# A gated delta-rule layer with a feed-forward layer on one core: on SP's DMA queue the residual and x of the third next chunk stand ahead of the inverse and the blocks

## The chip, the cores and the metric

One core of a Trainium2 chip runs one program. The metric is the device time of one execution in microseconds, the median of three runs; smaller is better.

## The reference

The input x is 4 sequences of 1024 tokens of 128 values. Two layers follow one another, both with a layer norm in front and a residual behind:

```python
x = x + attn(layernorm(x))
x = x + ffn(layernorm(x))
```

The attention has 16 heads of 64. It projects to q, k, v and a gate z, runs a causal convolution of 4 taps over q, k and v, applies silu, normalizes q and k, and then steps a state S per head through time:

```python
S = S * jnp.exp(gt)[..., None, None]
pred = jnp.einsum('bhk,bhkv->bhv', kt, S)
S = S + jnp.einsum('bhk,bhv->bhkv', kt, (vt - pred) * bt[..., None])
o = jnp.einsum('bhk,bhkv->bhv', qt, S)
```

The outputs are normalized per head, gated with silu(z) and projected back to 128. The feed-forward layer is three products with matrices of +1 and -1 and a relu behind the first two. All is float32.

## The kernel before

**Chunks.** The 1024 time steps are cut into 16 chunks of 64 (`C`). Within a chunk the recurrence is solved as a triangular system: the matrix of gram products is cut into 32 x 32 blocks, the diagonal blocks are inverted by substitution on POOL, and PE does the rest. A chunk has two halves q = 0, 1 of two sequences each (the names end in 0 and 1). `each_chunk` writes the body of chunks 0 and 1 out, then loops five times over two bodies (chunks 2 to 11), then writes out 12 to 15. In a body `m1`, `n1`, `n2`, `n3` are the chunk before and the three after.

**Software pipeline.** One body works on several chunks at once: the end of half 1 of chunk c - 1 (output projection and feed-forward layer), the solution and the state of chunk c, the values (`V0`, `V1`) and gates (`Zp0`, `Zp1`) of c + 1, the convolution, norms and gram products (`G00` to `G11`) of c + 2, and at its end the first two of the eight pairs of convolution tiles of c + 3 (`conv_pair`, L569). Each engine has its own list of this work, written out by hand in a function `chunk`, and goes through it strictly in that order. Semaphores tie the lists together: `is_full(name)` is reached when PE has filled a PSUM tile of that name, `is_empty(name)` when it has been read.

**What stands around the change, by engine.**

- SP (L375 to L404) issues every DMA of a body, all on one queue, and waits in front of each for what that DMA needs. `load_x` (L299) brings 67 columns of normalized x of four sequences into `xc`, which has two buffers by the chunk's parity; x of chunk c + 3 takes the buffer of c + 1, so it waits until the values of c + 1 have been computed (`V1`). `load_residual` (L316) brings the x that is added behind the attention into `x_res`, one buffer, so it waits until the residual add of half 0 has emptied `Wo0`. `put_inverse` (L339) waits for POOL's whole substitution (`subst`) and writes `inverse` to DRAM; `get_inverse` (L343) waits for it to land and reads it back, in another layout, with four DMAs into `V`. `put_blocks` (L325) writes the triangular blocks of c + 2 when DVE has made the last of them (`G11` empty), and `get_blocks` (L335) reads them back for POOL.
- POOL (L504 to L526) scales q, k and v of chunk c, then does the substitution of c + 1 (`substitute`, 31 steps of two instructions) in pieces between the decay of the state, the two gates and the two diagonals of c + 2 (`diagonal`, L445); the last four steps follow the diagonals. The second diagonal waits for DVE's first scan (`cumulate`, L1206).
- DVE's list ends with the residual add of half 0, the scans, the products of the gram tiles, then the first convolution taps of c + 3, the transpose of the inverse and the next taps:

```python
if nxt3:
    conv(n3, 0)
if nxt:
    turn_inverse(n1)
if nxt3:
    conv(n3, 1)
output(at, 0)
```

- PE's list ends with the values of c + 1, the four gram products with the feed-forward layer of half 0 between them, the first convolution pair of c + 3 (which waits for `xc`), the gates of half 0, the second pair (which waits until DVE's taps have freed the two PSUM banks of the first), the last product of the feed-forward layer and the gates of half 1.

Of the kernel before, what the change touches and what calls it, by code (L numbers as in the profile page):

```python
# [32 lines left out]
def step_on(at, n):  # L33

    par = (at.par + n) % 2
    return At(at.c + n, par, at.h + (at.par + n - par) // 2, at.key + n, at.turn)
# [35 lines left out]
def build(nc, x, w_qk, w_v, w_z, w_ba, conv_qk, conv_v, dt_bias, a_log, norm_w, w_o, k0, k1, k2, s0, s1, s2, out):  # L72
# [10 lines left out]
    with ctx:  # L83
# [115 lines left out]
        def is_full(name, at):  # L199
            slot, n = spot(name, at)  # L200
            return full[slot], n + 1

        def is_empty(name, at):
            slot, n = spot(name, at)
            return empty[slot], n + 1
# [42 lines left out]
        def flags(at):  # L248

            if not isinstance(at.turn, int) or not isinstance(at.c, int):  # L250
                return True, True, True, True
            return at.c > 0, at.c + 1 < NC, at.c + 2 < NC, at.c + 3 < NC
# [15 lines left out]
        def _(sp):  # L268
# [30 lines left out]
            def load_x(at):  # L299
                sp.dma_start(xc[:, at.par, :, :], x_dram[:, :, bass.ds(at.c * C, CW)]).then_inc(xc_in[at.par], 16)  # L300

            def load_xz(at):
                sp.dma_start(xz[:], x_dram[:, :, bass.ds(at.c * C + HALO, C)]).then_inc(xz_in, 16)

            def load_decay(at, q):
                for b in range(2):
                    sp.dma_start(decay[BH(b), q, :, :], decay_dram[bass.ds(at.c * NQ + q, 1), b, :, :].rearrange("o h t -> (o h) t")
                                 .partition_broadcast(HD)).then_inc(decay_in[q], 16)

            def load_cum(at, q):  # L310
                for a in range(2):
                    sp.dma_start(cum[BH(a), q, :, :, :].rearrange("p n b t -> p n (b t)"),
                                 cum_dram[bass.ds(at.c * NQ + q, 1), NP * a:NP * a + NP, :].rearrange("o h t -> (o h) t")
                                 .partition_broadcast(HD)).then_inc(cum_in[q], 16)

            def load_residual(at, q):  # L316
                for b in range(2):
                    sp.dma_start(x_res[BH(b), :], x[2 * q + b, bass.ds(at.c * C, C), :]).then_inc(res_in, 16)

            def store(at, q):  # L320
                sp.wait_ge(*is_empty(f"ff{q}", at))
                for b in range(2):
                    sp.dma_start(out[2 * q + b, bass.ds(at.c * C, C), :], o_out[BH(b), :]).then_inc(out_free, 16)

            def put_blocks(at):  # L325
                sp.wait_ge(*is_empty("G11", at))
                sp.sem_inc(settle_sp, 1)
                sp.wait_ge(blocks_in, at.c * 16)
                for b in range(2):
                    sp.dma_start(blocks_dram[0, b].rearrange("n s t -> s n t"),  # L330
                                 Lt_lo[QUAD(b, 0), :, :, :].rearrange("p q h t -> p (q h) t")).then_inc(blocks_out, 16)
                    sp.dma_start(blocks_dram[1, b].rearrange("n s t -> s n t"),
                                 Lt_hi[QUAD(b, 1), at.par, :, :, :].rearrange("p q h t -> p (q h) t")).then_inc(blocks_out, 16)

            def get_blocks(at):  # L335
                sp.wait_ge(blocks_out, at.c * 64 + 64)
                sp.dma_start(blocks[:], blocks_dram.rearrange("k b n s t -> (k b n) s t")).then_inc(blocks_in, 16)

            def put_inverse(at):  # L339
                sp.wait_ge(subst, at.c * SUBST + SUBST)  # L340
                sp.dma_start(inverse_dram.rearrange("k b n s t -> (k b n) s t"), inverse[:]).then_inc(inverse_out, 16)

            def get_inverse(at):  # L343
                if not (isinstance(at.c, int) and at.c == 0):
                    sp.wait_ge(*is_full("Z1", step_on(at, -1)))
                    sp.sem_inc(settle_sp, 1)
                sp.wait_ge(inverse_out, at.c * 16 + 16)
                for b in range(2):
                    for k in range(2):
                        sp.dma_start(V[QUAD(b, k), :, :, BLK * k:BLK * k + BLK].rearrange("p q h t -> p (q h) t"),  # L350
                                     inverse_dram[k, b].rearrange("n s t -> s n t")).then_inc(vt_in, 16)
# [23 lines left out]
            def chunk(at):  # L375
                prev, nxt, nxt2, nxt3 = flags(at)
                m1, n1, n2, n3 = step_on(at, -1), step_on(at, 1), step_on(at, 2), step_on(at, 3)
                if nxt2:
                    for q in range(NQ):
                        load_decay(n2, q)  # L380
                if nxt:
                    sp.wait_ge(*is_full("Zp1", at))
                    load_xz(n1)
                if prev:
                    store(m1, 0)
                    sp.wait_ge(*is_empty("Wo1", m1))
                    load_residual(at, 0)
                if nxt:
                    for q in range(NQ):
                        sp.wait_ge(decayed, at.c * NQ + q + 1)  # L390
                        load_cum(n1, q)
                if prev:
                    store(m1, 1)
                if nxt:
                    put_inverse(n1)
                    get_inverse(n1)
                sp.wait_ge(*is_empty("Wo0", at))
                load_residual(at, 1)
                if nxt3:
                    sp.wait_ge(*is_full("V1", n1))  # L400
                    load_x(n3)
                if nxt2:
                    put_blocks(n2)
                    get_blocks(n2)  # L404

            each_chunk(sp, chunk)
            last = fixed(NC - 1)
            store(last, 0)
# [1017 lines left out]
```

## Time and profile before

| what | us |
|---|---|
| median of 3 runs | 1601.7 (1599.62 to 1603.65) |
| profiled execution | 1600.56 |
| its span, first to last instruction | 1598.8 |
| PE busy | 1283.1 (80%) |
| POOL busy | 1060.7 (66%) |
| DVE busy | 968.1 (61%) |
| ACT busy | 677.7 (42%) |
| DMA, hardware queue | 25.7% of 16 engines |
| mean granted TensorE clock | 0.895 |

Busy shares are means over the span. The chain that ended last follows, from the last instruction backwards, at each step what released it; its shares by engine are PE 52%, issue 12%, DVE 11%, DMA 7%, POOL 7%, ACT 6% and SP's queue 4%. The granted clock is a share of 2.4 GHz: 1.00 is that level and 0.50 is 1.2 GHz; a value between is a stretch that had both.

### The profile page before, as it was taken

Reading aid. Unit: us, or ns where it says so; the run is one execution under the profiler, and the core shown is the slowest. Engines: PE = TensorE matmul, PEld = TensorE weight load, DVE = VectorE, ACT = ScalarE, POOL = GpSimd, SP = SyncE. Lnnn points to the kernel's source line nnn. Section 1 sums busy time; section 2 is a strip of 40 time slices with the busy share of each in tenths; the row PEclk is TensorE's granted clock in tenths of the full one; section 3 lists DMA queues with packets and bytes.
Section 4 is the critical chain, followed back from the end, with each engine's and each line's share of the span. In section 5 each row is a group of like instructions: output and inputs, shape, how many; then the busy total and the mean of one; then the engine's idle time right before and its main releaser. Section 6 shows DMA issues by size and latency. Waiting matters only on the chain.

```text
span 1598.8 us, 51434 instructions
## 1 busy us (share of the span) xinstructions
PE 1283.1 (80%) x21312; PEld 946.1 (59%) x21312; DVE 968.1 (61%) x1797; ACT 677.7 (42%) x1000; POOL 1060.7 (66%) x1244
## 2 busy tenths in 40 slices
PE   1436548888998979888889979897888889899886
PEld 1413337575766666565757666675757576667575
DVE  6444465767585846675575847666675758573331
ACT  1322324454454526363544536362535445453331
POOL 4001757777868676886777686867777787868910
PEclk9656656999999979999999989999999999998997
DMA  7931121222314041414123140404131231403100
GB/s 184 64 67 39 32 60 39 47 75 43 80 27 96 11 88 29 91 32 91 31 46 77 30 94 4 105 18 91 33 75 46 42 80 28 95 12 81 31 8 5
DMA packets 195891, 89.04 MB, mean 56 GB/s; under 512 B 168256, under 2 KB 182848, under 8 KB 195392
## 3 DMA queue, kind: packets, MB, share of 16 engines
q1 hardware_dynamic: 195648, 85.60, 25.7%
q8 instruction: 177, 2.90, 0.8%
q14 instruction: 66, 0.54, 0.1%
HBM read 64.06 MB, written 21.50 MB: 54 GB/s over the span
## 4 chain that ended last, share of the span: by engine, by line
PE 52%; issue 12%; DVE 11%; DMA 7%; POOL 7%; ACT 6%; SPq 4%; POOLq 0%; DVEq 0%; ACTq 0%
PE conv_bank L575 8%; PE pair L583 8%; PE pair L653 5%; PE pair L591 5%; DVE cv L1172 4%; POOL diagw L448 3%; PE pair L676 3%; PE pair L739 3%; POOL inverse L485 3%; DMA inverse_scratch<-inverse 3%; DMA xc<-x_scratch 2%; SPq L350 2%; PE pair L669 2%; PE pair L720 2%; PE pair L687 2%
## 5 line engine op out<-in xcount | busy, mean ns | idle before, releaser
L1172 DVE SCALAR_TENSOR_TENSOR cv<-conv_bank,conv_sb,cv 128x256 f32<-128x256 f32 x768 | 315.9, 475 | 229.7 <-ACT cv L914 229.5
L485 POOL TENSOR_TENSOR inverse<-inverse,outer 128x31 f32<-128x31 f32 (+15 forms) x496 | 318.1, 641 | 38.9
L483 POOL TENSOR_TENSOR outer<-blocks,inverse 128x31 f32<-128x31 f32 (+15 forms) x496 | 285.5, 576 | 74.9 <-DMA blocks<-blocks_scratch 40.5
L575 PE MATMUL conv_bank<-xc,w_qk_sb 128*128 128x268 f32 x512 | 178.9, 480 | 143.2 <-DVE cv L1172 75.4
L583 PE MATMUL pair<-w_v_sb,xc 128*64 128x512 f32 x1024 | 228.1, 598 | 0.0
L575 PEld LDWEIGHTS conv_bank<-xc,w_qk_sb 128*128 128x128 f32 x512 | 104.4, 225 | 190.6 <-DVE cv L1172 97.4
L448 POOL TENSOR_TENSOR diagw<-scan_start,w_tok 128x1024 f32<-128x1024 f32 x32 | 60.8, 1901 | 223.4 <-DVE w_tok L1204 152.3
L914 ACT ACTIVATE cv<-conv_bank,conv_sb 128x256 f32<-128x256 f32 x256 | 111.9, 475 | 175.7 <-PE conv_bank L575 134.4
L459 POOL TENSOR_TENSOR qk<-qk,cum 128x1024 f32<-128x1024 f32 x64 | 154.0, 2427 | 17.4 <-issue 13.8
L583 PEld LDWEIGHTS pair<-w_v_sb,xc 128*64 128x64 f32 x1024 | 71.1, 138 | 136.9 <-issue 135.0
L496 POOL TENSOR_TENSOR zo<-zo,zg 128x1024 f32<-128x1024 f32 x32 | 80.9, 2529 | 97.0 <-ACT zo L976 77.3
L758 PE MATMUL pair<-yT,w_sb 128*128 128x128 f32 x1024 | 125.5, 282 | 2.3 <-ACT yT L904 2.3
L758 PEld LDWEIGHTS pair<-yT,w_sb 128*128 128x128 f32 x1024 | 121.8, 197 | 6.6 <-ACT yT L904 5.5
L1241 DVE TENSOR_TENSOR v<-zo,gam_last 128x1024 f32<-128x1024 f32 x32 | 46.1, 1442 | 114.6 <-ACT zo L904 114.6
L904 ACT ACTIVATE yT<-pair,scale_ff 128x512 f32<-128x512 f32 x64 | 44.0, 687 | 126.4 <-PE pair L758 78.9
L653 PE MATMUL pair<-v,V 64*64 64x64 f32 x2048 | 85.3, 239 | 6.3 <-PE pair L653 4.6
L628 PE MATMUL pair<-qk 64*64 64x128 f32 x2048 | 71.6, 280 | 21.3 <-issue 21.3
L653 PEld LDWEIGHTS pair<-v,V 64*64 64x64 f32 x2048 | 76.5, 152 | 14.4 <-issue 10.8
L1211 DVE TENSOR_TENSOR_SCAN decay<-decay,diagw 128x1024 f32<-128x1024 f32 x32 | 77.3, 2416 | 11.7 <-POOL diagw L448 11.6
L965 ACT ACTIVATE V<-pair 32x512 f32<-32x512 f32 x64 | 37.6, 587 | 106.6 <-PE pair L720 106.2
L628 PEld LDWEIGHTS pair<-qk 64*64 64x64 f32 x2048 | 57.1, 135 | 39.0 <-issue 33.6
L676 PE MATMUL pair<-zo,PT 64*64 64x64 f32 x2048 | 75.2, 219 | 4.7 <-issue 4.5
(149 smaller groups left out, 2362.3 us busy)
## 6 DMA issues: line engine op xcount, KB each, us to landing
decay<-decay_scratch SPq DMA_DIRECT2D x64, 256.0 KB, 5.2
cum<-cum_scratch SPq DMA_DIRECT2D x64, 256.0 KB, 4.3
blocks<-blocks_scratch SPq DMA_DIRECT2D x16, 512.0 KB, 3.6
inverse_scratch<-inverse SPq DMA_DIRECT2D x16, 512.0 KB, 2.7
V<-inverse_scratch SPq DMA_DIRECT2D x64, 128.0 KB, 3.4
blocks_scratch<-Lt_lo SPq DMA_DIRECT2D x32, 128.0 KB, 3.2
blocks_scratch<-Lt_hi SPq DMA_DIRECT2D x32, 128.0 KB, 3.3
xc<-x_scratch SPq DMA_DIRECT2D x16, 134.0 KB, 2.9
```

What stands on the lines that cost most here:

```text
L448: tt(diagw[:], scan_start[:].unsqueeze(1).broadcast_to([128, H, C]), w_tok[:, q, :].unsqueeze(2).broadcast_to([128, H, C]), ALU.mult).then ...
L459: tt(t, t, cum[:, q, :, :, :], ALU.mult).then_inc(scaled_done, 1)
L483: link(tt(part, blocks[:, 0:r, r:r + 1].broadcast_to([LANES, r, w]), inverse[:, r:r + 1, r:BLK].broadcast_to([LANES, r, w]), ALU.mult), 2 * n)
L485: link(tt(inverse[:, 0:r, r:BLK], inverse[:, 0:r, r:BLK], part, ALU.subtract), 2 * n + 1)
L575: mm(bank_a[n % 2][:, 0:B * CW], w_qk_sb[:, 128 * n:128 * n + 128], xc[:, at.par, :, :].rearrange("p b t -> p (b t)"), start=True, stop=Tr ...
L583: last = mm(ps[BH(b), a, :], xc[:, at.par, 2 * q + b, j:j + C], w_v_sb[:, j, 512 * a:512 * a + 512], start=(j == 0), stop=(j == TAPS - 1))
L628: last = mm(ps[BH(b), a, 128 * k:128 * k + 128], qk[BH(a), at.par, NP + p, 2 * q + b, :], qk[BH(a), at.par, p:p + NP + 1:NP, 2 * q + b, :] ...
L653: last = mm(ps[BH(b), a, C * k:C * k + C], V[BH(b), q, 8 * a + k, :], v[BH(b), q, 8 * a + k, :], start=True, stop=True)
L676: last = mm(po[BH(b), a, C * k:C * k + C], PT[BH(b), at.par, q, 8 * a + k, :], zo[BH(b), q, 8 * a + k, :], start=False, stop=True, skip_gr ...
L758: last = mm(ps[:, 128 * n:128 * n + 128], w1_sb[:, k, 128 * n:128 * n + 128], h0T[:, k, :], start=(k == 0), stop=(k == NF - 1))
L914: go(cv[:, n % 8, :].rearrange("p (b t) -> p b t", t=C), bank_a[n % 2][:, 0:B * CW].rearrange("p (b t) -> p b t", t=CW)[:, :, 0:C], ACT.Co ...
L1172: ins = stt(c4, bank_a[k][:, 0:B * CW].rearrange("p (b t) -> p b t", t=CW)[:, :, tap:tap + C], conv_sb[:, n, tap:tap + 1], c4, ALU.mult, A ...
```

## The change

In SP's list of a body the residual of half 1 and x of c + 3, with their waits, move ahead of the write and the reads of the inverse of c + 1. The blocks stay behind the inverse. No other engine's list changes, and no transfer changes its size.

```diff
                 if prev:
                     store(m1, 1)
-                if nxt:
-                    put_inverse(n1)
-                    get_inverse(n1)
                 sp.wait_ge(*is_empty("Wo0", at))
                 load_residual(at, 1)
                 if nxt3:
                     sp.wait_ge(*is_full("V1", n1))
                     load_x(n3)
+                if nxt:
+                    put_inverse(n1)
+                    get_inverse(n1)
                 if nxt2:
                     put_blocks(n2)
                     get_blocks(n2)
```

SP in the body of chunk 0, before; `pair_full` and `pair_empty` are the semaphores of the three PSUM tiles behind `is_full` and `is_empty`, and `substitution` is POOL's count of substitution instructions:

```order
L341 DMA inverse_scratch<-inverse 128x1024 [waits substitution]
L350 DMA V<-inverse_scratch 32x32x32 [waits pair_full0,inverse_out]
L350 DMA V<-inverse_scratch 32x32x32 x3
L318 DMA x_res<-in_x 64x128 [waits pair_empty2]
L318 DMA x_res<-in_x 64x128
L300 DMA xc<-x_scratch 128x4x67 [waits pair_full0]
L330 DMA blocks_scratch<-Lt_lo 32x32x32 [waits pair_empty1,blocks_in]
```

SP at the same place with the change:

```order
L318 DMA x_res<-in_x 64x128 [waits pair_empty2]
L318 DMA x_res<-in_x 64x128
L300 DMA xc<-x_scratch 128x4x67 [waits pair_full0]
L341 DMA inverse_scratch<-inverse 128x1024 [waits substitution]
L350 DMA V<-inverse_scratch 32x32x32 [waits pair_full0,inverse_out]
L350 DMA V<-inverse_scratch 32x32x32 x3
L330 DMA blocks_scratch<-Lt_lo 32x32x32 [waits pair_empty1,blocks_in]
```

Three DMAs and two waits have moved ahead of five DMAs and their three waits; the first of the blocks' writes keeps its place.

SP in the first body of the loop (chunks 2, 4, 6, 8, 10), before, where waits on counts that a register holds stand as rows of their own:

```order
L340 REGISTER_ALU
L341 DMA inverse_scratch<-inverse 128x1024 [waits substitution]
L345 REGISTER_ALU
L347 ISA [waits pair_full1]
L350 DMA V<-inverse_scratch 32x32x32 [waits inverse_out]
L350 DMA V<-inverse_scratch 32x32x32 x3
L397 REGISTER_ALU
L318 ISA [waits pair_empty2]
L318 DMA x_res<-in_x 64x128
L318 ISA
L318 DMA x_res<-in_x 64x128
L400 REGISTER_ALU
```

The same place with the change:

```order
L394 REGISTER_ALU
L318 ISA [waits pair_empty2]
L318 DMA x_res<-in_x 64x128
L318 ISA
L318 DMA x_res<-in_x 64x128
L397 REGISTER_ALU
L300 ISA [waits pair_full0]
L300 DMA xc<-x_scratch 128x4x67
L340 REGISTER_ALU
L341 DMA inverse_scratch<-inverse 128x1024 [waits substitution]
L345 REGISTER_ALU
L347 ISA [waits pair_full1]
```

It is the same exchange: the residual and x, each behind its own wait, now come up before the wait for the substitution. The bodies of chunks 1 to 12 all have it; in 13 and 14 only the residual moves, since there is no x left to load, and in 15 nothing does.

## Rows read from the trace of the kernel before

**Rows 1.** Chain of waits in order of time, 735 to 755 us: start, us, what

```profile
735.89 3.91 DMA inverse_scratch<-inverse
...
744.09 2.74 DMA xc<-x_scratch
...
746.95 2.15 PE conv_bank L575 x4
```

**Rows 2.** Waits, 305 to 1437 us: engine line waited for: total us, times, longest

```profile
PE conv_bank L575 <- DMA xc<-x_scratch: 57.1, 13, 4.9
...
POOL diagw L448 <- DVE w_tok L1204: 53.7, 10, 5.8
...
POOL zo L496 <- ACT zo L976: 52.6, 17, 6.7
```

**Rows 3.** PE in order of time, 724 to 756 us (chunk 5)

```profile
725.03 7.09 PE L583 MATMUL pair<-w_v_sb,xc 128*64 128x512 f32 x32
...
741.07 1.10 PE L628 MATMUL pair<-qk 64*64 64x128 f32 x32
746.95 2.15 PE L575 MATMUL conv_bank<-xc,w_qk_sb 128*128 128x268 f32 x4 [4.78 <-DMA xc<-x_scratch]
748.89 3.55 PE L591 MATMUL pair<-w_z_sb,xz 128*128 128x512 f32 x4
752.27 1.07 PE L575 MATMUL conv_bank<-xc,w_qk_sb 128*128 128x268 f32 x4
...
754.07 1.88 PE L591 MATMUL pair<-w_z_sb,xz 128*128 128x512 f32 x4
```

**Rows 4.** SP's queue in order of time, 735 to 748 us

```profile
739.82 2.53 SPq L350 DMA_DIRECT2D V<-inverse_scratch  x4
742.60 1.23 SPq L318 DMA_DIRECT2D x_res<-in_x  x2
744.09 0.58 SPq L300 DMA_DIRECT2D xc<-x_scratch  x1
744.91 0.41 SPq L330 DMA_DIRECT2D blocks_scratch<-Lt_lo  x1
```

**Rows 5.** Line L350, 735 to 750 us: the four reads of V

```profile
L350 SPq DMA_DIRECT2D V<-inverse_scratch x4: 319/557/952, 739.8 to 741.4; - x4
...
DMA to landing us min/median/max: 2.2/3.5/3.9
```

**Rows 6.** DVE in order of time, 722 to 775 us (chunk 5)

```profile
725.24 0.29 DVE L1281 TENSOR_TENSOR x<-pair,x_res 128x128 f32<-128x128 f32 x1 [0.68 <-PE pair L739]
...
743.18 0.41 DVE L1225 TENSOR_TENSOR Lt_hi<-pair,decay 128x256 f32<-128x256 f32 x1
748.75 0.48 DVE L1172 SCALAR_TENSOR_TENSOR cv<-conv_bank,conv_sb,cv 128x256 f32<-128x256 f32 x1 [5.16 <-ACT cv L914]
749.64 2.05 DVE L1172 SCALAR_TENSOR_TENSOR cv<-conv_bank,conv_sb,cv 128x256 f32<-128x256 f32 x5 [0.41 <-ACT cv L914]
```

**Rows 7.** One stretch: us, busy us of each engine, PEclk, DMA share, GB/s

```profile
747.00:752.00 5.00, 5.00 (x8) 2.80 (x9) 2.84 (x7) 0.95 (x2) 5.00 (x3) 0.50 0.65 119
```

**Rows 8.** PE in order of time: the second convolution pair of chunks 0, 6, 12

```profile
319.88 1.17 PE L575 MATMUL conv_bank<-xc,w_qk_sb 128*128 128x268 f32 x4
...
841.75 1.07 PE L575 MATMUL conv_bank<-xc,w_qk_sb 128*128 128x268 f32 x4
...
1366.65 1.07 PE L575 MATMUL conv_bank<-xc,w_qk_sb 128*128 128x268 f32 x4
```

**Rows 9.** DVE in order of time: the last product of chunks 0, 6, 12

```profile
312.59 0.41 DVE L1225 TENSOR_TENSOR Lt_hi<-pair,decay 128x256 f32<-128x256 f32 x1
...
833.73 0.41 DVE L1225 TENSOR_TENSOR Lt_hi<-pair,decay 128x256 f32<-128x256 f32 x1
...
1359.81 0.41 DVE L1225 TENSOR_TENSOR Lt_hi<-pair,decay 128x256 f32<-128x256 f32 x1
```

## Prediction

> **What bounds the kernel now.** I read the page's shares first: PE is busy 80% of the span, POOL 66%, DVE 61%, so no engine is full and the question is which wait ends last. The chain of waits in order of time answers it. In every middle chunk the chain leaves POOL at the end of the substitution, goes through the write of the inverse, the four reads of `V` and the residual's issues on SP, and only then comes the transfer of `xc`, on whose landing PE starts again. In chunk 5 that is 735.89 to 746.95 [rows 1]. The names of the chunks count the `chunk` bodies from 0; the transfer at 744.09 is x of chunk 8.
>
> PE's and SP's lists, laid side by side, show that this order is one of the queue and not of the data. `load_x(n3)` needs only `V1` of the next chunk, whose matmuls run from 725.03 to 732.12 [rows 3]. SP issues the transfer at 744.09 [rows 4], 12.0 us later, because it stands behind the wait for the substitution (735.89) [rows 1], the wait for the inverse's landing (739.82) and two residual issues [rows 4]. PE ends its last gram product at 742.17 and idles 4.78 us for x [rows 3]. The list of waits sums this: 57.1 us in 13 times between 305 and 1437 us, one for each chunk 0 to 12 [rows 2].
>
> The idle has a second price. In the 5 us after it the granted clock is 0.50, the 1.2 GHz level [rows 7]; the first pair takes 2.15 us against 1.07 for the second, the first gates 3.55 against 1.88 for the second [rows 3], so 2.75 us more. That is chunk 5; in the others it is of this order or less.
>
> **The change part by part.** Nothing is added or removed: three DMAs and two waits of SP move ahead of five DMAs and three waits of the inverse. Only SP's order differs.
>
> *The residual.* Its wait is for `Wo0` to be empty, done at 725.53 (725.24 + 0.29) [rows 6]. In a chunk with a chunk after next that must come before the substitution's end: DVE adds this residual ahead of the first scan of the chunk after next, and POOL waits for that scan before its second diagonal and the last eight instructions of the substitution. The 32 KB are read a chunk later, so their earlier landing is worth nothing, and their issue falls into time in which SP waits.
>
> *x.* SP takes up the wait for `V1`, which comes at 732.12; with the 0.26 us between the residual's end (743.83) and x's issue (744.09) [rows 4] it issues at about 732.4, is free after 0.58 us, at 733.0, and the transfer lands after 2.74 us [rows 1], at 735.1. PE wants it at 742.17, so 7 us are to spare and the whole 4.78 us wait goes.
>
> *The inverse.* SP is free at 733.0 and the substitution ends at 735.89: 2.9 us to spare, so its write starts when it did. The four reads are issued as before, the last at 741.4, with at most 3.9 us to landing [rows 5], so `V` is there at 745.3. The blocks no longer stand behind residual and x: they start when their own wait allows, at 743.6 instead of 744.91 [rows 4, 6]. That lets POOL start its next substitution up to 1.3 us sooner, which I count as nothing since POOL waits for PE and DVE later in the chunk: 52.6 us for the results and 53.7 for the weights over the stretch [rows 2], 8.2 us a chunk, more than the gain below.
>
> A rule speaks against this part. In the trace x lands at 735.1 by the sum above and the inverse's write starts at 735.89, so the two don't overlap. The Trainium skill says (DMA: Bandwidth & Descriptors, Queues, rings and completion order) that on one queue descriptors are taken in ring order and that a semaphore counts up only after all earlier writes of that DMA engine. By that rule an x still in flight would hold back the inverse by up to its own 2.74 us, 13 x 2.74 = 36 us in all; by the rows it costs 0.
>
> *What is late next.* After x, PE's first convolution pair starts at 742.17 and the gates follow. The second pair needs its banks back from DVE, which comes to the taps only after its last products, at 743.59 (743.18 + 0.41) [rows 6]. DVE's first tap started 1.80 us after the pair before, at the low clock (748.75 after 746.95) [rows 3, 6], so at the full clock it can start right at about 743.6. Five of six taps take 2.05 us [rows 6]: the first bank is free at 745.65, and the second pair starts at about products' end + 2.1, 745.7. Before it started at 752.27 [rows 3]. Gain in chunk 5: 752.27 - 743.59 - 2.1 = 6.6 us. The transpose of `V` is ready to run at 746.05, after the sixth tap; `V` is there at 745.3, so it doesn't wait, by 0.75 us. All later work of the chunk on PE, ACT and DVE hangs on these and moves up as it is.
>
> The same subtraction for the others [rows 8, 9]: chunk 0: 319.88 - 313.00 - 2.1 = 4.8; chunk 6: 841.75 - 834.14 - 2.1 = 5.5; chunk 12: 1366.65 - 1360.22 - 2.1 = 4.3. Chunks 5 and 6 stand for the eleven between first and last: mean 6.05, so **the sum** is 4.8 + 11 x 6.05 + 4.3 = 75.7 us. The start (to 305) and the end (from 1437) have no such wait and stay.
>
> **Bounds of the gain.** From below the idle alone, 57.1 us: then the work after it starts earlier but keeps its length, the low clock included. From above idle plus the low clock in all chunks, with no new wait for DVE: 57.1 + 13 x 2.75 = 92.9. The sum lies about midway and follows from DVE's rows. I take 71, a quarter of the way from 75.7 to 57.1, because the transpose has only 0.75 us to spare and a `V` that lands later in some chunks takes that much back. The profiled execution took 1600.56 us (span 1598.8); 1600.56 - 71 = 1529.6. The median of the three runs stands 1.1 us higher, 1601.7, so **the forecast is 1531**.
>
> **The rivals.**
> - *A, the stretch keeps its length.* The gain is the idle alone: 1601.7 - 57.1 = 1545. For it: PE still pauses for DVE within the stretch, and the clock may fall all the same. Against it: that pause is under 1 us (gates end at 742.17 + 1.07 + 1.88 = 745.1, the pair starts at 745.7), where 4.78 us went before the low clock [rows 3, 7]. Chance 0.12.
> - *B, the inverse ends last.* `V` lands after DVE's sixth tap, and the transpose and all DVE work behind it wait. Against the 0.75 us to spare, 2 us of it a chunk cost 26 us: 1601.7 - 75.7 + 26 = 1552. For it: reads within a chunk land anywhere from 2.2 to 3.9 us [rows 5], and the blocks' writes now start before they have landed. Against: the blocks stand behind them in the queue. Chance 0.08.
> - *C, slower.* The wait for `V1` now stands in front of the inverse on SP. If `V1` came late, a finished substitution would lie there, and with it the transpose, DVE and PE. It costs nothing up to 2.9 us, then eats the 0.75 us and the 6.6 us gained: slower from `V1` about 10.3 us later against the substitution's end than now. At 12 us it is 13 x 1.7 = 22 us, 1624. Against it: `V1` comes 3.77 us before that end, and both hang on the same norms; POOL's last two diagonals, scans and steps would have to shrink away. The Trainium skill states the mechanism (DMA: Bandwidth & Descriptors, Anatomy of one DMA): a semaphore wait happens on the issuing sequencer, before dispatch. Chance 0.03.
> - *D, no change.* The convolution would find something else late at about 746.9. Its banks were freed by taps long before, weights are resident, so I see no candidate: 1602, chance 0.03.
>
> **How the numbers follow.** The forecast's case has 0.74: 1518 to 1541 by itself. Range: up to 1556, which takes in A and B (1552) with the 4 us between the lowest and highest of the runs shown; down to 1516, a gain of 85, between the sum and the upper bound. A measurement of this kernel tells about 0.3% (5 us) from no change. Faster 0.94 (forecast, A, B), within 0.3% 0.03 (D), slower 0.03 (C).
>
> **What would show it.** In the profile after: no PE wait for `xc` in the middle chunks; SP's list with x some 3.5 us ahead of the inverse; PE's first pair right behind the gram products, at 1.07 us, the granted clock near 1.00 there; the second pair about 2.1 us after DVE's products; the transpose behind the taps with no wait for `V`. Pair and gates still at 2.15 and 3.55 mean A; DVE waiting for `V` at L1230 means B; an inverse write that starts after a wait for PE at L300 while POOL is idle means C; a wait of the same length with another releaser at L575 means D. The forecast is wrong if the first pair starts at the gram products' end and the chunk is still not shorter: then a chain that these rows don't show took over.

## The result and the profile after

The changed kernel took 1562.2 us, the median of 4 runs (1557.02 to 1564.8), against 1600.66 for the kernel before on the same chip: ratio 0.9757, 95% interval 0.9724 to 0.979. The gain is 38.5 us, a little over half of the 70.7 forecast (1601.7 - 1531), and the time lies above the range, which ended at 1556. The profiled execution took 1557.02 us (span 1555.3, mean granted clock 0.903).

**The places that the prediction named.** SP's queue in order of time, behind chunk 5, as in [rows 4]:

```profile
708.86 1.21 SPq L318 DMA_DIRECT2D x_res<-in_x  x2
715.48 0.58 SPq L300 DMA_DIRECT2D xc<-x_scratch  x1
719.05 0.35 SPq L341 DMA_DIRECT2D inverse_scratch<-inverse  x1
722.48 2.30 SPq L350 DMA_DIRECT2D V<-inverse_scratch  x4
726.93 0.30 SPq L330 DMA_DIRECT2D blocks_scratch<-Lt_lo  x1
```

x is issued 3.57 us ahead of the inverse (3.5 forecast), and the blocks start 7.88 us behind the inverse's write, where it was 744.91 - 735.89 = 9.02 [rows 1, 4]. PE in order of time, the same chunk, as in [rows 3]:

```profile
724.24 1.10 PE L628 MATMUL pair<-qk 64*64 64x128 f32 x32
725.27 1.17 PE L575 MATMUL conv_bank<-xc,w_qk_sb 128*128 128x268 f32 x4
726.28 1.88 PE L591 MATMUL pair<-w_z_sb,xz 128*128 128x512 f32 x4
728.77 1.17 PE L575 MATMUL conv_bank<-xc,w_qk_sb 128*128 128x268 f32 x4 [0.62 <-DVE cv L1172]
```

The first pair starts right behind the last gram product with no wait for x, at 1.17 us for the pair (1.07 forecast) and 1.88 for the gates; the granted clock from 726 to 729 is 1.00. The second pair waits 0.62 us for DVE. DVE in order of time, as in [rows 6]:

```profile
726.35 0.41 DVE L1225 TENSOR_TENSOR Lt_hi<-pair,decay 128x256 f32<-128x256 f32 x1
726.68 2.43 DVE L1172 SCALAR_TENSOR_TENSOR cv<-conv_bank,conv_sb,cv 128x256 f32<-128x256 f32 x6
729.03 1.23 DVE L1230 STREAM_TRANSPOSE T<-V 128x1024 f32<-128x1024 f32 x1
```

The taps follow the last product at once, the second pair starts 728.77 - 726.76 = 2.0 us after it, and the transpose of `V` does not wait. So up to here the chunk went as written.

**Where the gain went.** I measured every chunk 0 to 12 from one write of the inverse to the next, in three parts, by the starts of PE's first output projection (L739) and first solve product (L653) behind the write. What follows a chunk's write belongs to the next body: the body's order on PE is the transpose of the gated output (L732), then *the corner products* of the triangular solution, which are L703 and L720 with the state products L640 and the output projection L739 between them, then the solve. Sums over the 13 chunks, us:

| kernel | write to output projection | to solve | to next write | all |
|---|---|---|---|---|
| before | 323.9 | 139.4 | 668.6 | 1131.8 |
| the change | 243.4 | 174.1 | 677.8 | 1095.4 |

The first part gained 80.5 us. The second lost 34.7, the third 9.2. What happens in the second is read from the line groups of PE, 320 to 1437 us before and 300 to 1400 after, which hold the same 13 rounds of these lines (busy, mean ns of one, idle before it and whom it waited for). L739 counts the projections of both halves, so half of its row lies outside the second part. Before:

```profile
L739 PE MATMUL pair<-w_o_sb,yT 128*128 128x128 f32 x416 | 56.5, 293 | 0.0
L703 PE MATMUL pair<-T,Lt_hi 32*32 32x32 f32 x1664 | 37.5, 194 | 6.9 <-PE pair L703 4.2 <-issue 2.7
L720 PE MATMUL pair<-V,Ms 32*32 32x32 f32 x1664 | 37.5, 192 | 12.0 <-ACT Ms L904 5.9 <-PE pair L720 2.1 <-issue 2.0
L640 PE MATMUL pair<-state,qk 64*64 64x64 f32 x1664 | 33.7, 231 | 0.4 <-issue 0.3
```

After:

```profile
L739 PE MATMUL pair<-w_o_sb,yT 128*128 128x128 f32 x416 | 57.3, 293 | 4.9 <-issue 4.9
L720 PE MATMUL pair<-V,Ms 32*32 32x32 f32 x1664 | 44.9, 208 | 20.2 <-issue 14.2 <-PE pair L720 3.3 <-ACT Ms L904 1.8
L703 PE MATMUL pair<-T,Lt_hi 32*32 32x32 f32 x1664 | 41.4, 202 | 10.6 <-issue 6.5 <-PE pair L703 4.2
L640 PE MATMUL pair<-state,qk 64*64 64x64 f32 x1664 | 36.7, 246 | 2.0 <-issue 2.0
```

Two prices: idle put down to "issue", for which the profile names no releaser, grew from 5.0 to 27.6 us, and the same matmuls were busy 180.3 us instead of 165.2. In the 13 stretches of the second part themselves, with everything that PE does there, PE is busy 140.4 us where it was 117.6, and idle 33.7 where it was 21.7. Eleven of the 13 have a mean granted clock below 1.00, down to 0.61; before it was three, down to 0.84. One chunk shows both prices. PE in order of time behind chunk 4, before (its inverse is written at 651.1):

```profile
677.16 0.69 PE L720 MATMUL pair<-V,Ms 32*32 32x32 f32 x32
678.01 0.90 PE L720 MATMUL pair<-V,Ms 32*32 32x32 f32 x32 [0.16 <-PE pair L720]
678.84 1.17 PE L575 MATMUL conv_bank<-xc,w_qk_sb 128*128 128x268 f32 x4
679.94 0.69 PE L703 MATMUL pair<-T,Lt_hi 32*32 32x32 f32 x32
```

The same pieces after (inverse written at 634.3):

```profile
654.02 0.69 PE L720 MATMUL pair<-V,Ms 32*32 32x32 f32 x32
654.87 0.31 PE L720 MATMUL pair<-V,Ms 32*32 32x32 f32 x9 [0.16 <-PE pair L720]
657.27 0.73 PE L720 MATMUL pair<-V,Ms 32*32 32x32 f32 x23 [2.08 <-issue]
657.93 2.15 PE L575 MATMUL conv_bank<-xc,w_qk_sb 128*128 128x268 f32 x4
660.01 1.06 PE L703 MATMUL pair<-T,Lt_hi 32*32 32x32 f32 x32
```

PE stops 2.08 us in the middle of a row of like matmuls, behind the 9th, where no data is waited for; then the pair takes 2.15 us instead of 1.17 and L703 1.06 instead of 0.69. Stretches of the same time before (us, busy of PE, PEld, DVE, ACT and POOL with instructions, granted clock, DMA share, GB/s):

```profile
669.00:673.00 4.00, 4.00 (x42) 2.57 (x42) 2.60 (x7) 2.30 (x4) 3.29 (x10) 1.00 0.96 210
673.00:677.00 4.00, 3.84 (x132) 3.65 (x124) 3.57 (x7) 1.20 (x3) 3.45 (x8) 1.00 0.14 32
677.00:681.00 4.00, 3.66 (x116) 2.80 (x116) 1.26 (x5) 2.01 (x4) 3.61 (x6) 1.00 0.08 21
```

And after:

```profile
648.00:652.00 4.00, 3.84 (x138) 3.26 (x136) 1.92 (x6) 3.06 (x5) 2.53 (x6) 1.00 0.87 259
652.00:656.00 4.00, 3.03 (x65) 2.67 (x57) 2.62 (x7) 0.00 (x0) 3.29 (x10) 1.00 0.90 185
656.00:660.00 4.00, 2.73 (x27) 1.76 (x27) 0.25 (x1) 1.65 (x3) 3.53 (x7) 0.69 0.09 23
660.00:664.00 4.00, 3.84 (x129) 3.66 (x128) 2.29 (x6) 2.56 (x4) 3.53 (x7) 0.50 0.02 4
```

Before, the DMA engines are 0.96 busy while PE runs 42 long matmuls in 4 us, and the corner products, over 110 matmuls in 4 us, come when the engines are nearly idle. After, the corner products begin at 0.87 to 0.90. By half microseconds the share is 1.19 from 654.5, 0.80 from 655.0 and 0.09 from 655.5, and PE stands from 655.18 to 657.27: the pause begins as the traffic ends and lies mostly behind it. That fits something that the traffic delays and that arrives after it; run 9 tells what PE waits for. The traffic is the read of the blocks and, behind it, the decay of c + 2, four transfers of 256 KB that open SP's next body (`load_decay`, L305). SP before and after, behind chunk 4:

```profile
665.30 0.34 SPq L337 DMA_DIRECT2D blocks<-blocks_scratch  x1
665.86 2.63 SPq L307 DMA_DIRECT2D decay<-decay_scratch  x4
```

```profile
647.43 0.34 SPq L337 DMA_DIRECT2D blocks<-blocks_scratch  x1
647.98 2.63 SPq L307 DMA_DIRECT2D decay<-decay_scratch  x4
```

Measured from the inverse's write the decay is issued at 14.8 us before and 13.7 after, 1.1 us sooner; PE's output projection has moved from 24.1 to 17.8, 6.3 sooner. PE's work moved up and the traffic hardly did, so the corner products now begin while the traffic runs.

### The profile page after: what moved, and what is told of

Its sections match the earlier page's. It is cut to its first block, busy times and chain, and to the rows that moved or that the text cites. A ratio compares the mean times of both kernels' runs of the same rounds, so it can differ in the third digit from the quotient of the medians.

```text
span 1555.3 us, 51434 instructions
## 1 busy us (share of the span) xinstructions
PE 1286.9 (83%) x21312; PEld 955.8 (61%) x21312; DVE 961.8 (62%) x1797; ACT 681.0 (44%) x1000; POOL 1061.0 (68%) x1244
## 4 chain that ended last, share of the span: by engine, by line
PE 55%; DVE 16%; issue 14%; ACT 5%; POOL 5%; DMA 3%; SPq 1%; DVEq 0%; POOLq 0%; ACTq 0%
PE conv_bank L575 8%; PE pair L583 7%; PE pair L653 6%; DVE cv L1172 5%; PE pair L758 4%; DVE decay L1211 3%; POOL diagw L448 3%; PE pair L676 3%; PE pair L739 3%; PE pair L703 3%; PE pair L750 3%; PE pair L720 2%; PE pair L640 2%; PE pair L628 2%; PE pair L669 2%
## 5 line engine op out<-in xcount | busy, mean ns | idle before, releaser
L485 POOL TENSOR_TENSOR inverse<-inverse,outer 128x31 f32<-128x31 f32 (+15 forms) x496 | 325.9, 657 | 38.9
L483 POOL TENSOR_TENSOR outer<-blocks,inverse 128x31 f32<-128x31 f32 (+15 forms) x496 | 279.1, 563 | 73.3 <-DMA blocks<-blocks_scratch 40.3
L575 PE MATMUL conv_bank<-xc,w_qk_sb 128*128 128x268 f32 x512 | 171.4, 463 | 88.3 <-DVE cv L1172 83.5
L575 PEld LDWEIGHTS conv_bank<-xc,w_qk_sb 128*128 128x128 f32 x512 | 97.5, 213 | 133.9 <-DVE cv L1172 109.3
L653 PE MATMUL pair<-v,V 64*64 64x64 f32 x2048 | 96.2, 261 | 5.3 <-PE pair L653 4.8
L653 PEld LDWEIGHTS pair<-v,V 64*64 64x64 f32 x2048 | 87.2, 172 | 14.5 <-issue 12.1
L950 ACT ACTIVATE v<-pair 128x512 f32<-128x512 f32 x64 | 34.8, 596 | 98.9 <-PE pair L583 98.9
```

The lines of the kernel that those rows point to most:

```text
L483: link(tt(part, blocks[:, 0:r, r:r + 1].broadcast_to([LANES, r, w]), inverse[:, r:r + 1, r:BLK].broadcast_to([LANES, r, w]), ALU.mult), 2 * n)
L485: link(tt(inverse[:, 0:r, r:BLK], inverse[:, 0:r, r:BLK], part, ALU.subtract), 2 * n + 1)
L575: mm(bank_a[n % 2][:, 0:B * CW], w_qk_sb[:, 128 * n:128 * n + 128], xc[:, at.par, :, :].rearrange("p b t -> p (b t)"), start=True, stop=Tr ...
L653: last = mm(ps[BH(b), a, C * k:C * k + C], V[BH(b), q, 8 * a + k, :], v[BH(b), q, 8 * a + k, :], start=True, stop=True)
```

## The experiments

Theory A: the traffic of the decay and the blocks holds up PE where it runs many short matmuls, and the pauses take the granted clock to 0.50. Letters in the expectations name the theories of these runs, not the rivals of the prediction. The runs came in three groups, each beside the kernel before on the same chip; its median was 1604.65 us (runs 1 to 4), 1607.87 (5 to 8) and 1609.3 (9), and the ratios are to it.

**1. The change, with the decay loads late** (`e1_decay_late`): they move behind the last store of SP's body (behind chunk 4 they are issued at 679.75, 53.5 us behind the inverse's write at 626.3, where it was 13.7).

```diff
-                if nxt2:
-                    for q in range(NQ):
-                        load_decay(n2, q)
                 if nxt:
...
                 if prev:
                     store(m1, 1)
+                if nxt2:
+                    for q in range(NQ):
+                        load_decay(n2, q)
```

> The changed kernel, with the four loads of decay of the chunk after next moved on SP from the start of a body to behind the second store, into the time of the values. Theory A (the reads of the blocks and of decay fill the DMA engines until some 20 us behind the inverse's write; PE now reaches the corner products 6.5 us sooner, its next instructions come late behind that traffic, it pauses, and the granted clock falls for the following 8 to 12 us): the pauses of over 1 us at L703, L640, L720 and L739 go, the granted clock stays at 1.00 between 20 and 36 us behind the inverse's write, and the 80 us that PE is ahead at the output projection are kept: 1515 to 1535 us. Theory B (the clock falls because PE comes to the small corner products without the earlier low stretch, whatever the DMA does): 1562 within 5 us, the clock falls in the same places. Theory C (POOL or the inverse binds further on): PE's pauses go but the time stays above 1550.

Measured: 1519.59 us (1516.5 to 1521.99), ratio 0.9467 [0.9436, 0.9497]. PE's groups, 300 to 1358 us, again 13 rounds:

```profile
L739 PE MATMUL pair<-w_o_sb,yT 128*128 128x128 f32 x416 | 53.1, 279 | 1.9 <-issue 1.9
L720 PE MATMUL pair<-V,Ms 32*32 32x32 f32 x1664 | 37.1, 192 | 12.6 <-ACT Ms L904 5.6 <-issue 2.8 <-PE pair L720 2.1
L703 PE MATMUL pair<-T,Lt_hi 32*32 32x32 f32 x1664 | 37.0, 192 | 8.0 <-PE pair L703 4.2 <-issue 3.8
L640 PE MATMUL pair<-state,qk 64*64 64x64 f32 x1664 | 31.1, 221 | 0.2 <-issue 0.2
```

The issue idle is 8.7 us, the busy time 158.3. Behind chunk 4 (inverse written at 626.3) the stretches are:

```profile
644.00:648.00 4.00, 3.84 (x90) 3.51 (x83) 2.62 (x7) 0.31 (x1) 3.37 (x9) 1.00 0.00 0
648.00:652.00 4.00, 3.54 (x139) 2.84 (x139) 2.52 (x7) 3.67 (x7) 3.53 (x7) 1.00 0.08 20
```

The engines are idle there, the clock stays at 1.00. The lost time is back, and this kernel is faster than both. Theory B (the same clock and the same 1562 us whatever the DMA does) and theory C (above 1550) fall.

**2. The kernel before, with the same move of the decay** (`e2_before_decay_late`), to see what the move is worth by itself. The diff is that of run 1.

> The kernel before with the same move of decay alone. Theory A: in the kernel before the chunks with an even number reach the corner products after the traffic has ended and lose nothing, those at the loop's end lose some 3 us in a stretch at the low clock: 1585 to 1600 us. Theory B: no change, 1600 within 5 us. If this alone gave 30 us or more, the gain of e1 would be that of the decay's place and not of its meeting the corner products.

Measured: 1596.33 us, ratio 0.9942 [0.9902, 0.9982]. So the move alone is worth some 8 us (3 to 16 by the interval); and with the decay out of the way the exchange on SP is worth 1596.33 - 1519.59 = 76.7 us, where the sum of the prediction was 75.7. That they agree to 1 us is in part luck: by the table below the first part gave 77.4 us, the second 4.5 more, and the third took 3.8 back.

**3. The kernel before, with the decay put where it meets the corner products** (`e3_before_decay_collide`): behind the first store (behind chunk 4 at 681.00, 22.5 us after the inverse's write).

```diff
-                if nxt2:
-                    for q in range(NQ):
-                        load_decay(n2, q)
...
                     store(m1, 0)
+                if nxt2:
+                    for q in range(NQ):
+                        load_decay(n2, q)
+                if prev:
                     sp.wait_ge(*is_empty("Wo1", m1))
```

> The kernel before with the loads of decay moved behind the first store, so that they run some 22 to 29 us behind the inverse's write, when PE of the kernel before is in its corner products. Theory A: the pauses and the low clock now come up in the kernel before too, in most chunks, 3 to 5 us each: 1620 to 1660 us. Theory B: 1600 within 5 us, no new pauses at L703 to L739.

Measured: 1618.95 us, ratio 1.0075 [1.0037, 1.0114]. The direction is theory A's and the pauses appear in a kernel that has nothing of the change; the size, 14.3 us, is just under what A expected. The table below has the parts: the stretch to the solve grew by 23.5 us and that to the next write by 9.0, but that to the output projection, from which the traffic had gone, shrank by 11.3.

**4. x alone ahead of the inverse, the residual left behind it** (`e4_x_alone`).

```diff
-                sp.wait_ge(*is_empty("Wo0", at))
-                load_residual(at, 1)
                 if nxt3:
                     sp.wait_ge(*is_full("V1", n1))
                     load_x(n3)
                 if nxt:
                     put_inverse(n1)
                     get_inverse(n1)
+                sp.wait_ge(*is_empty("Wo0", at))
+                load_residual(at, 1)
```

> The change without the residual: x alone stands ahead of the inverse, the residual stays between the inverse's reads and the blocks. Theories A and B alike: the time of the whole change, 1562 within 6 us, since the residual is read a chunk later; the blocks start up to 1.3 us later than with the whole change. If the residual had a part in it, 1570 or more.

Measured: 1577.78 us, ratio 0.9827 [0.9792, 0.9862]. This was missed: 1562 within 6 us was expected. But a cost of leaving the residual is not clear of the spread: the change itself, taken again in run 8, measured 1572.26 us, and the intervals of its ratio, 0.9749 to 0.984, and of this one overlap. Nor do the blocks and the decay behind them come much later: over chunks 0 to 11 the decay is issued 14.4 us behind the inverse's write on the mean, 14.2 with the change. Run 7 tells whether the residual's place counts when the decay is late.

**5. The decay loaded twice** (`e5_decay_twice`): run 1, and the same four transfers once more at the old place. No engine but SP waits for those, and the second ones bring the same values. (`load_decay` takes the semaphore that it raises as a third argument; those lines of the diff are left out.)

```diff
+                if nxt2:
+                    for q in range(2):
+                        load_decay(n2, q, early_in)
                 if nxt:
...
                 if nxt2:
+                    sp.wait_ge(early_in, at.c * 64 + 64)
                     for q in range(NQ):
-                        load_decay(n2, q)
+                        load_decay(n2, q, decay_in[q])
```

> Decay loads issued twice: at their old place (same four transfers, same values, nobody waits for them but SP, later) and again behind the last store, where DVE's wait belongs to the second ones. Theory A (it is the traffic itself, in the 8 us after the inverse, that holds up PE's instructions): the loss is back, 1550 to 1575 us against 1520 with the late loads alone, with issue pauses of 1 to 3.7 us at PE's corner products and a granted clock of 0.50 about 22 to 30 us after the inverse's write in most chunks. Rival W (moving the loads helped because of who waits for the decay, or because SP's list came free earlier, and not because of the traffic): nothing waits for the first loads, so 1515 to 1528, with no pauses.

Measured: 1577.43 us, ratio 0.9808 [0.9759, 0.9856]; the change itself on the same chip (`e8_change_again`) 1572.26, ratio 0.9795 [0.9749, 0.984].

> The change itself once more, so that the others can be set against it on the same chip: 1555 to 1568.

Rival W falls in its first part: transfers that nobody on a computing engine waits for bring the whole loss back, so it does not matter who waits for the decay. Its second part, that SP's list comes free earlier without them, this run doesn't tell apart, since the early loads occupy SP again; run 9 speaks against it, as the pauses there turn out to be waits for instructions and not for a transfer of SP. The change measured 1572.26 here, over what was expected, and 1562.2 in the first comparison; the intervals of the two ratios overlap.

**6. The same with half 0 alone loaded twice** (`e6_decay_half_twice`): in the early loads `range(1)` stands in place of `range(2)`, and 32 in place of 64 in the wait.

> As the run with the decay loaded twice, but only half 0 of it at the old place: half the added traffic (0.5 MB a chunk). Theory A: it ends some 2 us earlier, so fewer of PE's stretches meet it; between the two, 1525 to 1555. Rival W: 1515 to 1528 as with none. If it is all or nothing (one transfer in the way is enough): 1555 to 1575.

Measured: 1533.93 us, ratio 0.9544 [0.9493, 0.9595]: between none (1520) and all (1577), nearer to none. Half of the traffic brought back some 14 us, the other half some 43 more. That the second half does more harm because it ends later is one reading; half 1 alone was not run, so it is not shown.

**7. Run 4 with the decay loads late** (`e7_x_alone_decay_late`): the diffs of runs 4 and 1 together.

> Only x ahead of the inverse, the residual behind it, and the decay loads late. Theory A (x alone was 15 us slower than the whole change only because the blocks and the decay then come later, more of them in PE's way): the 15 us go with the traffic, 1515 to 1530. Rival R (the residual behind the inverse costs time by itself, on SP or through the blocks that come later to POOL): 1530 to 1540.

Measured: 1518.93 us, ratio 0.9456 [0.9414, 0.9498], the same as run 1. Rival R falls: with the decay late the residual's place is worth nothing by itself, so whatever it cost in run 4 hung on the traffic.

Runs 1 to 8 by the three parts of the first table (of each one's profiled execution), us over 13 chunks, with the pauses of over 0.34 us put down to issue in the middle part:

| kernel | to output projection | to solve | pauses in it | to next write | median |
|---|---|---|---|---|---|
| before | 323.9 | 139.4 | 1.5 | 668.6 | 1600.66 |
| 2 before, decay late | 319.1 | 136.9 | 4.0 | 673.6 | 1596.33 |
| 3 before, decay in the way | 312.6 | 162.9 | 14.9 | 677.6 | 1618.95 |
| the change | 243.4 | 174.1 | 22.6 | 677.8 | 1562.2 |
| 8 the change again | 241.9 | 185.9 | 26.7 | 674.9 | 1572.26 |
| 4 x alone | 241.5 | 188.6 | 25.7 | 678.5 | 1577.78 |
| 5 decay twice | 243.5 | 189.0 | 24.1 | 677.0 | 1577.43 |
| 6 half of it twice | 245.2 | 146.9 | 9.7 | 675.2 | 1533.93 |
| 1 decay late | 241.7 | 132.4 | 4.3 | 677.4 | 1519.59 |
| 7 x alone, decay late | 241.0 | 135.5 | 6.4 | 672.8 | 1518.93 |

Of the kernels with x ahead, the first part lies within 4.2 us and the last within 5.7; the middle one spans 56.6 and orders the times, but for two pairs that lie within 1 us of each other. The same kernel taken twice, the change and run 8, differs by 11.8 us in the middle part, so smaller differences there are not read.

**9. What PE waits for in a pause** (`e9_pad16`). In the changed kernel the breaks stand at fixed places of the program. Behind chunk 9, PE in order of time:

```profile
1076.54 0.44 PE L703 MATMUL pair<-T,Lt_hi 32*32 32x32 f32 x16
1077.94 0.44 PE L703 MATMUL pair<-T,Lt_hi 32*32 32x32 f32 x16 [0.96 <-issue]
1078.54 0.69 PE L703 MATMUL pair<-T,Lt_hi 32*32 32x32 f32 x32 [0.16 <-PE pair L703]
1079.17 1.16 PE L640 MATMUL pair<-state,qk 64*64 64x64 f32 x64
1080.26 1.72 PE L739 MATMUL pair<-w_o_sb,yT 128*128 128x128 f32 x13
1084.44 1.01 PE L739 MATMUL pair<-w_o_sb,yT 128*128 128x128 f32 x3 [2.46 <-issue]
```

From break to break are 16 + 32 + 64 + 13 = 125 matmuls, each with its weight load: 250 instructions, and the few semaphore and register instructions between them. The page of the profile has a queue of its own for instructions:

```profile
q8 instruction: 177, 2.90, 0.8%
```

Its 177 packets brought 2.90 MB, 16.4 KB each. The Trainium skill (Runtime: NRT & Kernel Launch, Instruction fetch mechanics) says that an engine's instructions are fetched in blocks of 16 KiB, 256 instructions, by a DMA queue of the sequencer's own; both numbers agree. To test it, 16 semaphore increments that nobody waits for were put ahead of PE's work in each body of the loop:

```diff
             def chunk(at):
...
+                if not isinstance(at.turn, int):
+                    for _ in range(16):
+                        settled()
                 if prev:
                     gated_T(m1, 1)
                 conv(2)
```

> The change with 16 semaphore increments, which nobody waits for, put ahead of PE's work in each of the two bodies of the loop. In the changed kernel PE's pause in chunks 2, 4, 6 and 8 stands at one place of the program, between the 9th and the 10th matmul of a piece of L720 that has 32, where no data is waited for. Theory F (the pause is a wait for the next piece of PE's own instructions, whose ends lie at fixed numbers of instructions): 16 instructions are 8 pairs of weight load and matmul, so the pause moves 8 matmuls up, between the 1st and the 2nd, and in the second body by 16 matmuls. Rival S (a wait for data or a semaphore that the profile does not name): it stays between the 9th and the 10th. The time is about that of the change, 1555 to 1590.

Measured: 1567.7 us, ratio 0.9735 [0.9594, 0.9876], and the breaks moved. The changed kernel in order of time behind chunk 10:

```profile
1170.22 0.31 PE L720 MATMUL pair<-V,Ms 32*32 32x32 f32 x9 [0.16 <-PE pair L720]
1171.25 0.56 PE L720 MATMUL pair<-V,Ms 32*32 32x32 f32 x23 [0.71 <-issue]
```

PE with the increments, behind the same chunk:

```profile
1174.16 0.59 PE L720 MATMUL pair<-V,Ms 32*32 32x32 f32 x25
1176.87 0.42 PE L720 MATMUL pair<-V,Ms 32*32 32x32 f32 x7 [2.12 <-issue]
1177.44 1.06 PE L720 MATMUL pair<-V,Ms 32*32 32x32 f32 x32
```

The break that stood behind the 9th matmul of the second row of 32 stands behind the 25th of the first: 9 + 32 - 25 = 16 matmuls, 32 instructions earlier. The expectation said 8 here and 16 in the other body, and had the bodies the wrong way round: what follows the write of an even chunk of the loop is the loop's second body, which has two lots of 16 instructions ahead of it. Behind chunk 9, in the first body, the break in L739 moved from the 13th to the 5th, by 8, and behind chunks 1 and 3, also in the first body, that in the last row of L720 moved from the 18th to the 10th; behind chunk 0, in a body ahead of the loop, it stayed between the 62nd and the 63rd matmul of L640. The page's queue for instructions has 181 packets in this run, 177 in all others. A break that follows the count of instructions and not the data is a wait for instructions; rival S falls. The parts of this run are 257.4, 164.3 (pauses 23.1) and 673.4 us: behind the odd chunks 3 to 9 a pause ahead of L732 grew from 1.1 to 1.7 us to 3.6 to 4.5, so a part of the loss lies in the first part there.

## Why the prediction was half right

- **x, the idle and the low clock behind it**: as written. No wait for x, the granted clock at 1.00 in the first pair, the second pair 2.0 us behind the products (2.1 written), `V` in time. Up to the second pair the 13 chunks gained 75.5 us by PE's starts; the sum was 75.7. Rivals A, B, C and D did not happen; the trace has no wait for `V1` that holds up a finished inverse. The rule that the prediction priced at up to 36 us was not put to the test: x landed 2.6 us after its issue, at 718.1, ahead of the inverse's write at 719.05.
- **The residual and the blocks**: counted as nothing. The blocks did start 1.1 us sooner (1.3 written). A cost of the residual's place was not clear of the spread (runs 4 and 8), and there is none once the decay is late (run 7). But the decay, which stands behind the blocks on the queue and which the prediction doesn't name, took part in the loss.
- **The step that failed** is the sentence "All later work of the chunk on PE, ACT and DVE hangs on these and moves up as it is." It moved up, but not as it was. Behind chunk 4 PE's output projection moved up by 6.3 us and the traffic by only 1.1, and PE's short corner products there ran out of instructions. Between output projection and solve 34.7 us were lost in the profiled execution: PE was busy 22.7 us longer (140.4 for 117.6), at a lower granted clock, and idle 12.0 us longer, as 21.1 us more of pauses (22.6 for 1.5) stood against 9 us less of other waits.
- **Behind the solve** another 9.2 us went. Run 1 has this loss too (677.4 against 668.6) without the traffic at the corner products; its cause was not tried. Runs 2 and 3, which leave x where it was, have 5.0 and 9.0 of it.
- **The rest**: the start and the end, outside the 13 chunks, were 7 us shorter in this execution (1600.56 - 1557.02 = 43.5, of which 36.4 lie in the chunks); chunk 0's write came between 302.9 and 306.9 us in these traces with no edit ahead of it but in the order of chunk 0, so I count this as spread and not as gain; no run tested that.
- The prediction looked for what would be late next among waits for data. The row that could have warned was in the stretches: a DMA share of 0.96 with 42 matmuls in 4 us, and right behind it 132.

That the pauses are waits for instructions, was shown, and that they grow with the DMA traffic that runs up to them. Where inside the chip the fetch is held up was not: no run tells a shared DMA engine from the memory behind it. The share of the low clock alone was not separated either, since it came only with pauses.

## What to carry to other kernels

When a change moves one engine's work earlier, look at what the DMA engines do in the stretch that it moves into, even if no transfer there is waited for; a block of many short instructions is the one that suffers. Pauses put down to issue at fixed counts of instructions, in the middle of like matmuls, are the sign; a second copy of the suspected transfer, for which nobody waits, tells traffic from dependence in one run. Here the cure was to move a load that nobody missed some 40 us later on its queue, which more than doubled the gain, from 38.5 to 85.1 us, some 8 of them the move's own.

## What the runs showed of the hardware

PE's supply of instructions is not free of the data's traffic. Behind stretches with the DMA engines about 0.9 busy and PE at up to 138 matmuls in 4 us, PE stood for up to 3.65 us (behind chunk 12) at breaks about 250 instructions apart; with the engines nearly idle, pauses at the same lines were 8.7 us in 13 chunks instead of 27.6, the longest there 1.51. The Trainium skill (Runtime: NRT & Kernel Launch, Instruction fetch mechanics) calls the cost of crossing such a block mostly hidden; that holds for the kernel before (5.0 us) and not here. A long pause is paid twice: after the 2.08 us before 657.27 the granted clock was 0.69 (656 to 660) and then, in the 4 us from 660 in which PE was busy for 3.84, 0.50, the 1.2 GHz level. Not every pause is: behind chunk 10, with 0.71 us, it stayed at 1.00 up to the solve.
